# Masking the scores once instead of the running maxima in every batch

## The chip, the cores and the metric

The kernel runs on one core of a Trainium2 chip. The metric is the device time of one execution in microseconds (us); it is read from the median of several runs, and one further execution was recorded by the hardware profiler.

The engines are named as in the profile: PE (TensorE), DVE (VectorE), ACT (ScalarE), POOL (GpSimd) and SP (SyncE, which issues the transfers). Each has its own queue and works it off in order; they meet at semaphores.

## The reference

A block of gated cross attention in the form of mLSTM, followed by a quantised gated feed-forward net, over 16 batches of 256 positions by 256 features, with 4 heads of 64. The part that matters here is the attention:

```python
cs = jnp.cumsum(log_sigmoid(fg), axis=2)
log_D = where(ltr, cs - swapaxes(cs, 2, 3), -inf) + swapaxes(ig, 2, 3)     # ltr: lower triangle
max_log_D = jnp.max(log_D, axis=-1, keepdims=True)
D = jnp.exp(log_D - max_log_D)
qk = einsum('bhsd,bhtd->bhst', qh, kh) / sqrt(DH)
C = qk * D
normalizer = maximum(abs(sum(C, -1)), exp(-max_log_D))
h = einsum('bhst,bhtd->bhsd', C / (normalizer + 1e-6), vh)
h_norm = (h - mean(h)) * rsqrt(var(h) + 1e-5) * outnorm_scale              # over each head's 64
x = x + h_norm        # q is the layer norm of x; k and v are ctx
x = x + ffn(layernorm(x))
```

The kernel rewrites log_D - max_log_D as a[t] - runmax[s], where a[t] is the input gate less the running sum of the forget gates at key t, and runmax[s] is the running maximum of a up to query s. So D is exp(a[t] - runmax[s]) for t <= s and zero above. The factor 1/(normalizer + 1e-6) is never applied to h; the kernel adds 1e-5 (normalizer + 1e-6)^2 to the variance instead, which comes to the same after the norm.

## The kernel before, in words

**Stage 1 (0 to about 60 us).** For each batch DVE computes the layer norm's statistics and the normalised query (`stats`, `stats_join`, `norm_q`), POOL its reciprocal root (`rstd1`), PE transposes the query and computes the scores of key against query, and ACT copies them from PSUM into SBUF, scaled (`evac_scores`). The scores of all 16 batches stay in SBUF: per batch 4 heads by (256 queries for the first 128 keys, then 128 queries for the second 128 keys). Beside this DVE quantises the feed-forward weights in blocks.

**Between the stages (about 59 to 76 us).** DVE, ACT and PE compute a and the running maximum; the latter is written to memory, and SP later reads it back four heads at a time, broadcast to all 128 partitions (`load_max`, into `max_bc`, two buffers in turn). Then the weights are transposed on PE, scaled by ACT (`scale_weights`) and split by DVE into two 16-bit parts (`split_weights`: a cast and a subtraction, nine times).

**Stage 3 (about 76 to 220 us), the attention.** Each engine has a `step3(b, u)`, which calls its parts with a lag: the part with lag 2 works on batch b - 2. The first steps are written out, the others run in a loop of four batches. The order of the calls is the order on the engine's queue. Keys lie on partitions, queries on the free axis.

- POOL: `masks` (L548 and L550: two selects that put 1e30 where the key lies behind the query, into `max_hi` and `max_bc`), `v_means` (L540, copies the value's head mean into a column; PE's sum waits for it), `gain` (L567, power -0.5 of the head's variance), `rstd2` (L586), `output_scale` (L574), `residual` (L580).
- ACT: `decays_low`, exp(a - runmax) for the first 128 keys, which waits for `masks`; `norm2`, the second layer norm applied; `squares` (L733) of the centred heads; `decays_high` for the other keys; `evac_xnt`.
- DVE: `head_sums` (copies two columns per head out of PSUM), `shift2` (L1304), `normaliser_half` (L1238), `head_center` (L1230, reads PSUM, writes the centred heads), `normaliser` (L1245), `products` low (L1256, decay times score, 128x1024), `normaliser_eps` (L1250), `head_squares` (L1261), `head_variance` (L1266, which squares the normaliser, and L1269), `stats2_raw`, `products` high (L1256, 128x512), `stats2`, `stats2_eps`, `head_scale` (L1276), `max_xn` (from the sixth step on).
- PE: `weighted_sum` of a batch (its two halves wait for the two products), and the transposes of the normalised output.

The parts of one batch follow one another across steps: DVE's `head_variance` of batch n stands in step n + 2, POOL's `gain` of n in POOL's step n + 3, DVE's `head_scale` waits for `gain`, POOL's `output_scale` for `head_scale`, `residual` for `output_scale`.

**Stages 4 to 6 (about 220 to 498 us)** are the feed-forward net: gate and up projections, their scales, the product, and the down projection. The change touches nothing there.

The two lines in which masks and decays meet before the change:

```python
pool.affine_select(out=max_bc[s][:, :, 0:P], in_=max_bc[s][:, :, 0:P], compare_op=ALU.is_ge, fill=NEVER,
                   base=0, pattern=[[0, NH], [1, P]], channel_multiplier=-1).then_inc(masked, 1)
act.wait_ge(masked, n + 1)          # in decays_low
```

Of the kernel before, what the change touches and what calls it, by code (L numbers as in the profile page):

```python
# [29 lines left out]
P = 128  # L30
BATCH = 16
SEQ = 256
# [35 lines left out]
def bass_xattn_ffn(nc, x, ctx_nat, ctx_t, gate_w, gate_b, norm_scale, w_gate, w_up, w_down, out):  # L68
# [5 lines left out]
    with es:  # L74
        def sb(name, shape, dt=F32):
            return es.enter_context(nc.sbuf_tensor(name, shape, dt))
# [10 lines left out]
        def at(off, n):  # L87
            return arena[:, off:off + n]
# [33 lines left out]
        floor_n = sb("floor_n", [P, 2, HALVES * NH])  # L122
        floor_w = sb("floor_w", [P, 2, HALVES * NH])
        floor_w2 = sb("floor_w2", [P, 2, HALVES * NH])
# [29 lines left out]
        max_bc = [at(A_TMP + i * 1024, 1024).rearrange("p (h s) -> p h s", h=NH) for i in range(2)]  # L154
        max_hi = [at(A_TMP + 2048 + i * 512, 512).rearrange("p (h s) -> p h s", h=NH) for i in range(2)]
        decay = [at(A_TMP + 9216 + i * SCORES, SCORES) for i in range(2)]
# [21 lines left out]

        SX, INV_X, CG, SG, INV_G, SGK, CU, SU, INV_U, SGS, INV_GS, OUT_SCALE, SO, INV_O, CO, WMUL, WFAC, WP2, SGU = range(19)

# [67 lines left out]
        n_ready = sem("n_ready")  # L248
        w_ready = sem("w_ready")
        w2_ready = sem("w2_ready")  # L250
# [252 lines left out]
        def _(pool):  # L503
            pool.memset(ident[:, :], 0.0).then_inc(masks_zeroed, 1)
            pool.memset(tri[:, :], 1.0).then_inc(masks_zeroed, 1)
            pool.memset(ones[:, :], 1.0)
            pool.memset(minus_half[:, :], -0.5)
            pool.wait_ge(masks_zeroed, 1)
            pool.affine_select(out=ident[:, :], in_=ident[:, :], compare_op=ALU.not_equal, fill=1.0, base=0,
# [16 lines left out]
            pool.wait_ge(consts_loaded, 32)  # L526

            pool.wait_ge(gates_evac, GROUPS)
            pool.wait_ge(scores_ready, 2 * BATCH)
# [11 lines left out]

            def masks(n, v):

                s = v % 2
                loads = (n // 2 + 1) * 16 if isinstance(n, int) else max_count(v)
                pool.wait_ge(max_loaded[s], loads)
                apart(pool, loads)
                pool.affine_select(out=max_hi[s], in_=max_bc[s][:, :, P:SEQ], compare_op=ALU.is_ge, fill=NEVER, base=0,  # L548
                                   pattern=[[0, NH], [1, P]], channel_multiplier=-1)
                pool.affine_select(out=max_bc[s][:, :, 0:P], in_=max_bc[s][:, :, 0:P], compare_op=ALU.is_ge, fill=NEVER,  # L550
                                   base=0, pattern=[[0, NH], [1, P]], channel_multiplier=-1).then_inc(masked, 1)

            reg = [None]

            def v_count(v):


                return reg[0] * 32 if v == UNROLL - 1 else reg[0] * 32 + 32

            def max_count(v):  # L560
                return reg[0] * 32 + (v // 2 + 1) * 16

# [25 lines left out]
            def step3(b, u):  # L588
                lagging(masks, 0, b, u)
                lagging(v_means, 1, b, u)  # L590
                lagging(gain, 3, b, u)
                lagging(rstd2, 4, b, u)
                lagging(output_scale, 3, b, u)
                lagging(residual, 3, b, u)
# [42 lines left out]
        def _(act):  # L637
# [64 lines left out]
            def a_col(half, n, h):  # L702
                return a_nat[:, half, n * NH + h:n * NH + h + 1] if isinstance(n, int) else \
                    a_nat[:, half, bass.ds(n * NH + h, 1)]

            def decays_low(n, v):

                s = v % 2
                act.wait_ge(masked, n + 1)
                apart(act, n + 1)  # L710
                if due(n - 1):
                    act.wait_ge(pv_done, n - 1)
                    apart(act, n - 1)
                for h in range(NH):
                    last = act.activation(decay[s][:, place(h) * SEQ:(place(h) + 1) * SEQ], max_bc[s][:, h, :], ACT.Exp,  # L715
                                          bias=a_col(0, n, h), scale=-1.0)
                last.then_inc(exp_done, 1)

            def decays_high(n, v):

                s = v % 2
                for h in range(NH):
                    last = act.activation(decay[s][:, NH * SEQ + place(h) * P:NH * SEQ + (place(h) + 1) * P], max_hi[s][:, h, :], ACT.Exp,
                                          bias=a_col(1, n, h), scale=-1.0)
                last.then_inc(exp_done, 1)

            def squares(n, v):
                act.wait_ge(head_ready, n + 1)
                apart(act, n + 1)
                if due(n):  # L730
                    act.wait_ge(ssq_ready, n)
                    apart(act, n)
                act.activation(square, head[v % 2], ACT.Square).then_inc(sq_ready, 1)  # L733

            def norm2(n, v):
# [22 lines left out]

            over_batches(act, step3, 0, 2)
            norm2(BATCH - 4, 0)  # L760
# [305 lines left out]
        def _(dve):  # L1066
# [179 lines left out]

            def normaliser_eps(n, v):
                s = v % 2
                dve.wait_ge(n_ready, n + 1)
                dve.tensor_scalar(floor_w[:, s, :], floor_n[:, s, :], NORM_EPS, LN_EPS ** 0.5, ALU.add, ALU.mult).then_inc(w_ready, 1)  # L1250

            def products(n, v, half):
                off, size = ((0, NH * SEQ), (NH * SEQ, NH * P))[half]
                part = decay[v % 2][:, off:off + size]
                dve.wait_ge(exp_done, 2 * n + (half + 1))
                dve.tensor_tensor(part, part, scores_of(n, off, size), ALU.mult).then_inc(c_ready, 1)  # L1256

# [5 lines left out]
            def head_variance(n, v):  # L1263
                s = v % 2
                dve.wait_ge(w_ready, n + 1)
                dve.tensor_tensor(floor_w2[:, s, :], floor_w[:, s, :], floor_w[:, s, :], ALU.mult).then_inc(w2_ready, 1)  # L1266
                dve.wait_ge(ssq_ready, n + 1)
                dve.wait_ge(w2_ready, n + 1)
                dve.scalar_tensor_tensor(head_var[:, s, :], sumsq[:, s, :], 1.0 / DH, floor_w2[:, s, :],  # L1269
                                         ALU.mult, ALU.add).then_inc(var_ready, 1)  # L1270
# [41 lines left out]
            def step3(b, u):  # L1312
                lagging(head_sums, 2, b, u)
                lagging(shift2, 4, b, u)
                lagging(normaliser_half, 2, b, u)
                lagging(head_center, 2, b, u)
                lagging(normaliser, 2, b, u)
                lagging(lambda n, v: products(n, v, 0), 0, b, u)
                lagging(normaliser_eps, 2, b, u)
                lagging(head_squares, 2, b, u)  # L1320
# [11 lines left out]
            def center_all(n, v, between=None):  # L1332
                head_sums(n, v)
                if between:
                    between()
                normaliser_half(n, v)
                head_center(n, v)
                normaliser(n, v)
                normaliser_eps(n, v)

# [271 lines left out]
```

## Time and profile before

| | |
|---|---|
| median of three runs | 500.91 us (499.59 to 501.03) |
| the profiled execution, its own time | 499.68 us |
| its span in the trace | 497.9 us |
| busy: DVE, PE, ACT, POOL | 389.5, 354.9, 305.0, 228.5 us |
| granted TensorE clock, mean | 0.767 of full speed |

The shares of busy time are means over stages with different limits. The change lies in the end of stage 1, the stretch between the stages and stage 3, so these have to be read by themselves: in the order of time, engine beside engine. In a timeline an instruction's time runs from its start on the engine to its end, so a short operation that shows a long time was held up while it ran.

### The profile page before, as it was taken

The page shows a single profiled execution, that of the slowest core. Times are in us where ns is not written, and L with a number is a line of the kernel's source. Part 1 is how long each engine was busy: PE and PEld are TensorE (multiplying, and loading weights), DVE is VectorE, ACT ScalarE, POOL GpSimd, SP SyncE. Part 2 cuts the span into 40 slices and gives each one's busy share as a digit, 9 for nine tenths or more (in the row PEclk, how much of TensorE's full clock was granted, in tenths as well). Part 3 has the DMA queues.
Part 4 walks back from the last instruction along what each step waited for, and adds up shares of the span by engine and source line. Part 5 has one row for each costly group of instructions (what it writes and reads, how often), then busy time and mean ns, then how long its engine had stood idle before and what let it go on. Part 6 is the DMA issues. An engine that isn't in the chain of part 4 may idle for free.

```text
span 497.9 us, 7279 instructions
## 1 busy us (share of the span) xinstructions
PE 354.9 (71%) x2108; PEld 249.5 (50%) x2108; DVE 389.5 (78%) x730; ACT 305.0 (61%) x432; POOL 228.5 (46%) x191
## 2 busy tenths in 40 slices
PE   2998867878777869149999999999500000599997
PEld 2776647868676768124444443333100000388886
DVE  5999387899999999844566459999997888756551
ACT  1676766565656463344545479999939997524220
POOL 4433123898899998400000027777757775000000
PEclk9999975555555555559999999999855555699999
DMA  8940062464335420100000003530323300224342
GB/s 323 384 173 0 20 158 85 126 170 127 122 89 162 135 84 1 58 27 0 0 0 0 0 1 165 214 127 0 144 110 109 144 1 0 84 86 170 115 138 84
DMA packets 27654, 48.98 MB, mean 98 GB/s; under 512 B 17968, under 2 KB 19696, under 8 KB 26096
## 3 DMA queue, kind: packets, MB, share of 16 engines
q1 hardware_dynamic: 27632, 48.73, 28.5%
q8 instruction: 9, 0.15, 0.1%
q14 instruction: 13, 0.11, 0.1%
HBM read 33.98 MB, written 14.75 MB: 98 GB/s over the span
## 4 chain that ended last, share of the span: by engine, by line
DVE 33%; PE 31%; ACT 15%; issue 11%; POOL 6%; DMA 1%; DVEq 1%; SPq 0%; ACTq 0%; POOLq 0%
PE psum L1012 15%; PE psum L1045 13%; POOL head_gain L567 5%; ACT arena L800 5%; ACT arena L826 4%; DVE umax L1414 4%; DVE gsmax L1439 3%; DVE arena L1256 3%; DVE floor_n L1245 2%; DVE wg_area L1444 2%; DVE sumsq L1261 2%; DVE bn_raw L1092 2%; DVE xmax L1310 2%; ACT arena L805 1%; DVE arena L1109 1%
## 5 line engine op out<-in xcount | busy, mean ns | idle before, releaser
L613 POOL TENSOR_TENSOR arena<-arena,wg_area 128x1024 int32 x24 | 56.8, 2366 | 100.3 <-DVE wg_area L1444 100.3
L976 PE MATMUL psum<-arena 128*128 128x66 f32 x256 | 68.9, 424 | 24.6 <-POOL arena L540 18.8
L976 PEld LDWEIGHTS psum<-arena 128*128 128x128 f32 x256 | 61.7, 331 | 29.9 <-issue 26.7
L1012 PE MATMUL psum<-arena,wu_parts 128*128 (+1 forms) x288 | 65.9, 380 | 4.3 <-ACT arena L797 3.5
L1045 PE MATMUL psum<-wd_parts,arena 128*128 128x256 f16 x576 | 64.5, 276 | 4.4 <-DVE arena L1557 4.4
L1012 PE MATMUL psum<-arena,wg_area 128*128 (+1 forms) x288 | 64.2, 387 | 3.3 <-DVE arena L1399 3.3
L1045 PEld LDWEIGHTS psum<-wd_parts,arena 128*128 128x128 f16 x576 | 57.0, 99 | 12.0 <-issue 4.7
L863 PE MATMUL psum<-ident,red 128*128 128x128 f32 x6 | 2.5, 410 | 70.5 <-DVE red L1377 54.0
L1407 DVE TENSOR_REDUCE gmax<-arena (+1 forms) x24 | 29.3, 1220 | 27.5 <-ACT arena L784 27.5
L1012 PEld LDWEIGHTS psum<-arena,wu_parts 128*128 128x128 f16 x288 | 27.0, 98 | 42.6 <-ACT arena L797 9.2
L1012 PEld LDWEIGHTS psum<-arena,wg_area 128*128 128x128 f16 x288 | 28.5, 99 | 38.8 <-issue 6.1
L784 ACT ACTIVATE arena<-psum 128x1024 f32 (+1 forms) x24 | 24.6, 1024 | 33.2 <-PE psum L1012 33.2
L743 ACT ACTIVATE arena<-arena,shift,rstd 128x256 f32<-128x256 f32 (+1 forms) x32 | 17.5, 593 | 42.2 <-DVE shift L1304 42.2
L851 ACT ACTIVATE arena<-arena,sc 128x1536 int16<-128x1536 int32 x15 | 22.9, 1569 | 32.4 <-DVE arena L1557 26.6
L626 POOL TENSOR_TENSOR arena<-arena 128x1024 int32<-128x1024 int32 (+1 forms) x15 | 35.6, 2392 | 15.4 <-ACT arena L800 9.4
L979 PE MATMUL psum<-arena 128*128 128x66 f32 x128 | 40.6, 421 | 0.0
L863 PEld LDWEIGHTS psum<-ident,red 128*128 128x128 f32 x6 | 1.0, 165 | 72.5 <-issue 58.3
L1566 DVE SCALAR_TENSOR_TENSOR arena<-psum,sc,arena 128x256 f32<-128x256 f32 x32 | 15.4, 482 | 27.8 <-PE psum L1045 27.2
L715 ACT ACTIVATE arena<-arena,a_nat 128x256 f32<-128x256 f32 x64 | 27.3, 497 | 14.4 <-POOL arena L550 9.4
L979 PEld LDWEIGHTS psum<-arena 128*128 128x128 f32 x128 | 35.0, 333 | 0.0
L800 ACT ACTIVATE arena<-arena,sc 128x1024 int32<-128x1024 f32 (+1 forms) x24 | 27.0, 1133 | 8.3 <-DVE sc L1474 8.3
L1502 DVE TENSOR_REDUCE omax<-arena 128x1 f32<-128x1024 int32 (+1 forms) x24 | 28.4, 1211 | 4.3 <-POOL arena L626 4.2
(149 smaller groups left out, 821.9 us busy)
## 6 DMA issues: line engine op xcount, KB each, us to landing
arena<-running_max SPq DMA_DIRECT2D x16, 512.0 KB, 3.8
up_spill<-arena SPq DMA_DIRECT2D x4, 1536.0 KB, 5.1
arena<-up_spill SPq DMA_DIRECT2D x4, 1536.0 KB, 6.6
arena<-x SPq DMA_DIRECT2D x8, 512.0 KB, 6.1
arena<-ctx_t SPq DMA_DIRECT2D x4, 1024.0 KB, 7.6
arena<-ctx_nat SPq DMA_DIRECT2D x16, 256.0 KB, 4.9
x_spill<-arena SPq DMA_DIRECT2D x8, 512.0 KB, 2.7
arena<-x_spill SPq DMA_DIRECT2D x8, 512.0 KB, 4.1
```

The lines of the kernel that those rows point to most:

```text
L567: pool.tensor_tensor(head_gain[:, s, :], head_var[:, s, :], minus_half[:, :], ALU.pow).then_inc(gain_ready, 1)
L613: pool.tensor_tensor(int_pair(c, j), int_pair(c, j), sigq[j], ALU.mult).then_inc(gs_ready, 1)
L626: pool.tensor_tensor(int_pair(up_slot, j), int_pair(gate_slot, j), int_pair(up_slot, j), ALU.mult).then_inc(o_rest, 1)
L715: last = act.activation(decay[s][:, place(h) * SEQ:(place(h) + 1) * SEQ], max_bc[s][:, h, :], ACT.Exp, bias=a_col(0, n, h), scale=-1.0)
L784: act.activation(slot_pair(slot, j), bank_pair[j], ACT.Copy).then_inc(evac_sem, 1)
L800: act.activation(int_pair(slot, j), slot_pair(slot, j), ACT.Copy, scale=col(INV_U)).then_inc(uq_ready, 1)
L976: last = pe.matmul(o, decay[s][:, place(h) * SEQ + half * P:place(h) * SEQ + (half + 1) * P], v_aug[v // PAIR][:, v % PAIR, 0, h, :], star ...
L979: last = pe.matmul(o, decay[s][:, NH * SEQ + place(h) * P:NH * SEQ + (place(h) + 1) * P], v_aug[v // PAIR][:, v % PAIR, 1, h, :], start=Fa ...
L1012: last = pe.matmul(bank[ft][:, :], parts[:, wp, k, ft * P:(ft + 1) * P], chunk_xq(c, xp, k), start=(n == 0 and k == 0), stop=(n == 2 and k ...
L1045: last = pe.matmul(bank[t][:, 0:HID], o_parts[v][:, o:o + P], wd_parts[:, wp, k, :], start=(q == 0 and k == 0), stop=(q == 2 and k == FT - 1))
L1407: dve.tensor_reduce(dst, slot_pair(slot_of(c), j), AX.X, ALU.max, apply_absolute_value=True).then_inc(done, 1)
L1502: dve.tensor_reduce(dst, int_pair(slot, j), AX.X, ALU.max, apply_absolute_value=True).then_inc(omax_done, 1)
```

## The change

Before, the maxima of every batch are masked by POOL before ACT takes the exponential, so that the decays above the diagonal come out as zero. After, POOL masks the scores themselves, with zeros, once: 32 selects (16 batches, two blocks of 128 keys by 4 x 128 queries) that stand on POOL's queue right behind `rstd1`, before its first work of stage 3. ACT then takes the exponential of the unmasked maxima as soon as they are loaded. Above the diagonal that may be greater than one, even infinite, so DVE's product first clamps the factor at one: `tensor_tensor` becomes `scalar_tensor_tensor` with minimum and multiplication. DVE's product also waits for the selects.

The second part: the shift by 1e-6, the factor and the square of the normaliser, two small DVE operations (`normaliser_eps` and the first line of `head_variance`), become one ACT activation behind the squares of the heads. For this DVE's order changes: `normaliser_half` moves ahead of `shift2`, and `normaliser` ahead of `head_center`. ACT's first eight steps are written out instead of four, since ACT now counts loads in its loop.

```diff
@@ POOL
+            pool.memset(col(W_SHIFT), NORM_EPS * LN_EPS ** 0.5)
...
             over_batches(pool, lambda b, u: lagging(rstd1, 0, b, u))
             pool.wait_ge(consts_loaded, 32)
 
+            for n in range(BATCH):
+                for half in range(HALVES):
+                    block = scores_of(n, half * NH * SEQ, NH * (SEQ, P)[half]).rearrange("p (q s) -> p q s", q=NH)[:, :, 0:P]
+                    pool.wait_ge(scores_evac, n * 2 + (half + 1))
+                    pool.affine_select(out=block, in_=block, compare_op=ALU.is_ge, fill=0.0, base=0,
+                                       pattern=[[0, NH], [1, P]], channel_multiplier=-1).then_inc(masked, 1)
             pool.wait_ge(gates_evac, GROUPS)
...
-            def masks(n, v):
-
-                s = v % 2
-                loads = (n // 2 + 1) * 16 if isinstance(n, int) else max_count(v)
-                pool.wait_ge(max_loaded[s], loads)
-                apart(pool, loads)
-                pool.affine_select(out=max_hi[s], in_=max_bc[s][:, :, P:SEQ], compare_op=ALU.is_ge, fill=NEVER, base=0,
-                                   pattern=[[0, NH], [1, P]], channel_multiplier=-1)
-                pool.affine_select(out=max_bc[s][:, :, 0:P], in_=max_bc[s][:, :, 0:P], compare_op=ALU.is_ge, fill=NEVER,
-                                   base=0, pattern=[[0, NH], [1, P]], channel_multiplier=-1).then_inc(masked, 1)
...
             def step3(b, u):
-                lagging(masks, 0, b, u)
                 lagging(v_means, 1, b, u)
@@ ACT
             def decays_low(n, v):
 
                 s = v % 2
-                act.wait_ge(masked, n + 1)
-                apart(act, n + 1)
+                loads = (n // 2 + 1) * 16 if isinstance(n, int) else reg[0] * 32 + (v // 2 + 1) * 16
+                act.wait_ge(max_loaded[s], loads)
+                apart(act, loads)
...
                 act.activation(square, head[v % 2], ACT.Square).then_inc(sq_ready, 1)
+                act.activation(floor_w2[:, v % 2, :], floor_n[:, v % 2, :], ACT.Square,
+                               bias=col(W_SHIFT), scale=LN_EPS ** 0.5).then_inc(w2_ready, 1)
@@ DVE
-            def normaliser_eps(n, v):
-                s = v % 2
-                dve.wait_ge(n_ready, n + 1)
-                dve.tensor_scalar(floor_w[:, s, :], floor_n[:, s, :], NORM_EPS, LN_EPS ** 0.5, ALU.add, ALU.mult).then_inc(w_ready, 1)
-
             def products(n, v, half):
...
                 dve.wait_ge(exp_done, 2 * n + (half + 1))
-                dve.tensor_tensor(part, part, scores_of(n, off, size), ALU.mult).then_inc(c_ready, 1)
+                dve.wait_ge(masked, 2 * n + (half + 1))
+                apart(dve, n)
+                dve.scalar_tensor_tensor(part, part, 1.0, scores_of(n, off, size), ALU.min, ALU.mult).then_inc(c_ready, 1)
...
             def head_variance(n, v):
                 s = v % 2
-                dve.wait_ge(w_ready, n + 1)
-                dve.tensor_tensor(floor_w2[:, s, :], floor_w[:, s, :], floor_w[:, s, :], ALU.mult).then_inc(w2_ready, 1)
                 dve.wait_ge(ssq_ready, n + 1)
                 dve.wait_ge(w2_ready, n + 1)
...
             def step3(b, u):
                 lagging(head_sums, 2, b, u)
+                lagging(normaliser_half, 2, b, u)
                 lagging(shift2, 4, b, u)
-                lagging(normaliser_half, 2, b, u)
+                lagging(normaliser, 2, b, u)
                 lagging(head_center, 2, b, u)
-                lagging(normaliser, 2, b, u)
                 lagging(lambda n, v: products(n, v, 0), 0, b, u)
-                lagging(normaliser_eps, 2, b, u)
                 lagging(head_squares, 2, b, u)
@@ DVE, the last two batches
                 normaliser_half(n, v)
+                normaliser(n, v)
                 head_center(n, v)
-                normaliser(n, v)
-                normaliser_eps(n, v)
```

## Rows read from the trace of the kernel before

**Rows 1.** Busy time in the steps of stage 3: stretch, length, PE, PEld, DVE, ACT, POOL, clock, DMA.
```profile
95.60:194.10 98.50, 77.62 (x341) 71.26 (x340) 94.35 (x215) 58.59 (x142) 88.95 (x83) 0.50 0.40 116
```

**Rows 2.** Chain that ended last, whole kernel: start us, us, engine, output, line.
```profile
95.57 1.67 POOL head_gain L567
...
110.60 1.66 POOL head_gain L567
...
135.10 1.66 POOL head_gain L567
...
186.13 1.66 POOL head_gain L567
194.09 1.67 POOL head_gain L567
```

**Rows 3.** The same chain, one step of stage 3, 149 to 154 us.
```profile
149.34 1.14 DVE arena L1256
150.47 0.52 DVE floor_w L1250
151.00 0.58 DVE sumsq L1261
...
151.76 0.18 DVE head_var L1269
...
152.11 1.66 POOL head_gain L567
```

**Rows 4.** Timeline, the rest of that step: start us, us, engine, line, operation.
```profile
153.79 0.69 DVE L1276 TENSOR_TENSOR arena<-arena,head_gain 128x512 f32<-128x512 f32 x1 [0.17 <-POOL head_gain L567]
153.81 1.24 POOL L586 TENSOR_TENSOR rstd<-rstd,minus_half 128x2 f32<-128x2 f32 x1
...
155.01 1.26 POOL L574 TENSOR_TENSOR arena<-arena,scale_row 128x512 f32<-128x512 f32 x1
155.08 1.21 DVE L1304 SCALAR_TENSOR_TENSOR shift<-mean_var,rstd 128x2 f32<-128x2 f32 x1
...
156.56 1.27 POOL L580 TENSOR_TENSOR arena<-arena 128x512 f32 x1 [0.28 <-POOL arena L574]
...
156.89 0.95 DVE L1245 TENSOR_TENSOR floor_n<-floor_n,o_cols 128x8 f32<-128x8 f32 x1
157.59 0.62 ACT L733 ACTIVATE arena<-arena 128x512 f32<-128x512 f32 x1
...
157.77 1.71 POOL L548 TENSOR_SCALAR_AFFINE_SELECT arena<-arena 128x512 f32<-128x512 f32 x1
```

**Rows 5.** Timeline at the end of stage 3, a step without selects.
```profile
191.78 1.27 POOL L540 COPY arena<-gates 128x8 f32<-128x8 f32 x1
...
198.21 0.15 DVE L1238 SCALAR_TENSOR_TENSOR floor_n<-o_cols,floor_nat 128x8 f32<-128x8 f32 x1
...
198.35 1.27 POOL L580 TENSOR_TENSOR arena<-arena 128x512 f32<-128x512 f32 x1
```

**Rows 6.** Timeline, end of stage 1 and between the stages.
```profile
50.38 0.71 POOL L523 TENSOR_TENSOR rstd<-rstd,minus_half 128x2 f32<-128x2 f32 x1 [0.18 <-POOL rstd L520]
...
59.01 0.29 DVE L1181 TENSOR_TENSOR arena<-gates,gate_bias 128x128 f32<-128x128 f32 x1 [6.92 <-ACT gates L654]
...
61.64 0.29 DVE L1197 SCALAR_TENSOR_TENSOR arena<-arena 128x128 f32<-128x128 f32 x1
...
70.69 0.42 DVE L1174 CAST wu_parts<-arena 128x512 f16<-128x512 f32 x1
...
71.75 0.86 DVE L1174 CAST wd_parts<-arena 128x512 f16<-128x512 f32 x1
...
73.57 0.85 DVE L1174 CAST wd_parts<-arena 128x512 f16<-128x512 f32 x1
```

**Rows 7.** The second select's line and the product's line, over the kernel.
```profile
L550 POOL TENSOR_SCALAR_AFFINE_SELECT arena<-arena x16: 632/632/816, 72.3 to 184.9; 128x512 f32<-128x512 f32 x16
...
L1256 DVE TENSOR_TENSOR arena<-arena x32: 668/951/1226, 76.4 to 194.7; 128x1024 f32<-128x1024 f32 x16, 128x512 f32<-128x512 f32 x16
```

More of the change, by code:

```diff
@@ L122, in bass_xattn_ffn @@
         floor_n = sb("floor_n", [P, 2, HALVES * NH])
-        floor_w = sb("floor_w", [P, 2, HALVES * NH])
         floor_w2 = sb("floor_w2", [P, 2, HALVES * NH])
@@ L154, in bass_xattn_ffn @@
         max_bc = [at(A_TMP + i * 1024, 1024).rearrange("p (h s) -> p h s", h=NH) for i in range(2)]
-        max_hi = [at(A_TMP + 2048 + i * 512, 512).rearrange("p (h s) -> p h s", h=NH) for i in range(2)]
         decay = [at(A_TMP + 9216 + i * SCORES, SCORES) for i in range(2)]
@@ L176, in bass_xattn_ffn @@
         x_res = at(A_X, BATCH * HALVES * HID)
-        SX, INV_X, CG, SG, INV_G, SGK, CU, SU, INV_U, SGS, INV_GS, OUT_SCALE, SO, INV_O, CO, WMUL, WFAC, WP2, SGU = range(19)
+        SX, INV_X, CG, SG, INV_G, SGK, CU, SU, INV_U, SGS, INV_GS, OUT_SCALE, SO, INV_O, CO, WMUL, WFAC, WP2, SGU, W_SHIFT = range(20)
         def col(i):
@@ L248, in bass_xattn_ffn @@
         n_ready = sem("n_ready")
-        w_ready = sem("w_ready")
         w2_ready = sem("w2_ready")
@@ L558, in v_count @@
                 return reg[0] * 32 if v == UNROLL - 1 else reg[0] * 32 + 32
-            def max_count(v):
-                return reg[0] * 32 + (v // 2 + 1) * 16
             def gain(n, v):
@@ L704, in a_col @@
                     a_nat[:, half, bass.ds(n * NH + h, 1)]
+            reg = [None]
             def decays_low(n, v):
                 s = v % 2
-                act.wait_ge(masked, n + 1)
-                apart(act, n + 1)
+                loads = (n // 2 + 1) * 16 if isinstance(n, int) else reg[0] * 32 + (v // 2 + 1) * 16
+                act.wait_ge(max_loaded[s], loads)
+                apart(act, loads)
                 if due(n - 1):
@@ L722, in decays_high @@
                 for h in range(NH):
-                    last = act.activation(decay[s][:, NH * SEQ + place(h) * P:NH * SEQ + (place(h) + 1) * P], max_hi[s][:, h, :], ACT.Exp,
+                    last = act.activation(decay[s][:, NH * SEQ + place(h) * P:NH * SEQ + (place(h) + 1) * P], max_bc[s][:, h, P:SEQ], ACT.Exp,
                                           bias=a_col(1, n, h), scale=-1.0)
@@ L757, in step3 @@
                 lagging(evac_xnt, 5, b, u)
-            over_batches(act, step3, 0, 2)
+            for b in range(2 * UNROLL):
+                step3(b, b % UNROLL)
+            with act.Fori(2, BATCH // UNROLL) as it:
+                reg[0] = it
+                for u in range(UNROLL):
+                    step3(it * UNROLL + u, u)
             norm2(BATCH - 4, 0)
```

## The prediction

> **What bounds the kernel now.** The table in front gives DVE the most busy time, but the change touches 51 to 220 us, so I read that stretch by itself: first the busy times by stretch, then the chain of waits through stage 3, then the timeline of one step, engine beside engine.
>
> From 95.6 to 194.1 us DVE is busy for 94.35 and POOL for 88.95 of 98.5 us, PE for 77.6, ACT for 58.6 [rows 1]. Two engines at 96 and 90% that feed each other set the pace; PE and ACT do not. The chain shows it: `gain` on POOL comes back once per step, 12 steps from 95.57 to 194.09. The first two last 7.51 each, the next three 8.17, the next six (135.10 to 186.13) 8.51, the last, which has no selects any more, 7.96 [rows 2].
>
> The timeline says what the busy time hides. `shift2`, 16 numbers wide in two columns, takes 1.21 us: it begins at 155.08 and ends at 156.29, when POOL's `output_scale` ends (155.01 + 1.26). `normaliser` (128x8) lasts until 157.84, and POOL's `residual` until 157.83 [rows 4]. In the other direction the first select, 0.63 alone [rows 7], takes 1.71 while the low product runs [rows 4]; 1.14 [rows 3] + 0.6 is that. So a DVE operation with two inputs in SBUF and a POOL operation that reads SBUF exclude each other, whole instructions at a time. `head_center`, which reads PSUM, runs during `residual`. The loop of a step is therefore not one of data alone: gain, rstd2 (held by `head_scale`, below), output_scale, residual, low product (let in when residual ends), `normaliser_eps` (0.52 of the chain: it waits for the first select), head squares, variance, gain [rows 3, 4].
>
> **Part by part: what is gone from a step.** I add up the loop without selects and without the two small DVE operations. From the start of `gain` to that of `rstd2` 1.70 (152.11 to 153.81), to `output_scale` 1.20, to `residual` 1.55, its length 1.27 [rows 3, 4]; then the low product 1.14, the head squares 0.58, then 0.10 to the variance (0.18 now, from 151.58 to 151.76, of which I give half to the square that goes), and 0.35 from the variance's start to `gain` (151.76 to 152.11) [rows 3]. The sum is 7.89. That step lasts 8.51 now; the difference, 0.62, is `normaliser_eps` with its wait for the select (0.52) and the square (about 0.1). The 7.96 of the last step [rows 2] is the same sum measured without selects and with both small operations.
>
> The selects themselves give back less than the 1.26 us that they occupy POOL, because the chain leaves POOL there: `v_means` takes the first select's place and is held behind the product just so. The step without selects shows that copy at 1.27 us [rows 5].
>
> In the three steps before the loops begin, `rstd2` starts just ahead of `head_scale` and is not held. The same power takes 0.71 in stage 1 [rows 6] against 1.24 [rows 4]; less some 0.2 of waiting for `head_scale`, I take 0.37 off: 7.5 instead of 8.17. The first two steps stay at 7.5: they run at this sum already. Steps: 3 x 0.66 + 6 x 0.62 + 0.1 = **5.9 us** gained. If the reordering shifted some overlaps the other way, half of it; if POOL's freed time let the product in ahead of `residual`, up to 9.
>
> **The new order on DVE.** `normaliser` moves ahead of `head_center`. Between the end of `output_scale` (156.27) and the start of `residual` (156.56) DVE has 0.29 us in which nothing holds it [rows 4]. `normaliser_half`, held like `shift2` now, ends at about 156.29; `normaliser` needs its result (0.04 to 0.1 later, the gap to the variance being 0.1) and would start at 156.33 to 156.39, ahead of `residual` by 0.2. Then `head_center` (not held; 0.69, as `head_scale` of the same 128x512 [rows 4]) is done at about 157.1, before `residual` ends. Cost nothing; without that cover 0.69 per step, the whole gain. In the last steps POOL's code is written out and the gap is smaller: there `normaliser_half` runs from 198.21 to 198.36 and `residual` starts at 198.35 [rows 5]. There I expect `normaliser` to come too late, so `head_center` moves behind `residual`, some 0.9 later; less what the small operations give back, **+0.5** at the end of stage 3 (0 to 0.9).
>
> **The selects in their new place.** POOL is free at 51.1 (50.38 + 0.71) [rows 6]. 32 selects at 0.63, started some 0.6 apart, are 19 us. By 59.0, while DVE waits anyway (6.92 idle), 13 are done. The other 19 run against DVE's chain to the running maximum and against the weight splits. What that costs a split is in the trace, since the first batches' selects run beside the last splits now: the cast starts every 1.06 us (70.69 to 71.75) without selects, every 1.82 with them (71.75 to 73.57), and the cast itself takes 0.86 instead of 0.42 [rows 6]. That is one select between any two operations, 0.38 lost for each.
> From 59.0 to the scan some four operations on the chain have two SBUF inputs (the first at 59.01, the one at 61.64 [rows 6]); each meets a select halfway, 0.25 on average, 1.0 in all. The small operations on one column between them may each be held too: 1.2 more; no row shows one beside a select, so 0 to 1.2. About 7 or 8 selects are then left for the splits: 8 x 0.38 = 3.0, less the four that stand there now (1.5). So 1.0 to 2.2, plus 1.5 (fewer are left if more was spent before, so the sum moves little): **+2.9 us** (1.5 to 4). Nothing covers it: DVE works through the splits without pause and goes straight into the first product, and ACT's `scale_weights` waits for the splits. PE's first sum and `v_means` move along; POOL ends its selects at some 73 us (51.1 + 19 + about 3 held by DVE), before the first product (76.4 now [rows 7]), so the new wait on them is free.
>
> **Equal in cost.** The wait for the loaded maxima moves from POOL to ACT; the transfer is issued more than a step ahead and POOL, nearly always busy, starts its select without waiting for it [rows 4]. ACT's new square of 128x8 (0.2 to 0.3, by its neighbour of 0.62 for 128x512 [rows 4]) ends at about 158.5, the variance needs it at 159.7. The product as `scalar_tensor_tensor`: the one of that kind with two f32 inputs in SBUF takes 0.29 for 128x128, as the plain `tensor_tensor` of 128x128 does [rows 6]; so 0 for it.
>
> The Trainium skill, "Vector Engine (DVE) Microarchitecture Reference", section "Points that are easy to get wrong", says otherwise: a scalar_tensor_tensor with two SBUF sources that are not bf16 runs at half throughput. The row of 0.29 does not show that. By that rule the time would be rival 3's.
>
> **Sum.** -5.9 + 2.9 + 0.5 = -2.5 us. From the profiled 499.68 that makes 497.2; the median of the runs stands 1.2 above the profiled run, so I forecast **498.4 us** against 500.91.
>
> **Rivals.**
> 1. The front costs little or the loop closes up further: if the selects slip between DVE's operations (1 instead of 2.9), or the product overtakes `residual`, the sum is -4.4 to -7: about 495. For it: POOL is off the chain until 71 us now. Against: one select between any two operations, above.
> 2. `normaliser` loses its race to `residual` in every step. Then `head_center` and the product follow 0.69 later, 7.89 becomes 8.58, and the loop gains nothing: +2.9 + 0.5 + 0.3 = 504.6. It decides at 0.29 us after `output_scale` ends; the margin is 0.2. Against it only this margin.
> 3. The clamped product streams at half the rate. The two shapes differ by 512 numbers and 0.56 us [rows 7], so 1.1 and 0.55 more per batch. DVE, busy without pause, passes about 1.4 of it on: 7.89 + 1.4 = 9.3 in 10 steps, 14 more, and 498.4 becomes about 513. Against: the 0.29.
> 4. It doesn't do what it says: ACT's square comes late, and the variance waits for ACT where it waited for the select. It needs ACT 1.2 us later than now; then a step keeps some 8.2 and the kernel 501.
>
> **How the numbers follow.** Chances: forecast 0.58 (its own range 496.0 to 500.8), rival 1 0.18, rival 2 0.14, rival 3 0.04, rival 4 0.06. 0.3% (1.5 us) is about what a measurement of this kernel tells from no change. Of the forecast's 0.58, 0.45 lie below 499.4, 0.12 between, 0.01 above. Faster: 0.45 + 0.18 = 0.63; within: 0.12 + 0.06 = 0.18; slower: 0.01 + 0.14 + 0.04 = 0.19. The range leaves out rivals 2 and 3, and the far end of rival 1: 494.0 to 502.5.
>
> **What would show it.** Intervals of `gain` of 7.5 to 7.9 (right), 8.5 (rival 2, with the centred heads behind `residual`); the low product directly behind `residual`, 1.14 long (2.2 in rival 3); casts of 0.86 from about 66 us on and the first product at some 79.4 instead of 76.5; `v_means` of 1.27; variance behind the head squares, not behind ACT. The prediction fails if the DVE operations up to 66 us are not held, or if the order in the 0.29 us turns.

## The result, and the profile after

The changed kernel takes 493.85 us in the median of four runs (492.45 to 494.42) against 500.46 (499.59 to 501.03; four runs here, three in the table in front): the ratio is 0.9865, 95% interval 0.9839 to 0.9892, so 6.6 us faster. The forecast was 498.4 with 494.0 to 502.5; the direction is right, the size is not, and the time lies just under the range.

The profiled run of the changed kernel took 493.80 us, its span is 492.1 against 497.9. The chain of waits, whole kernel, gives the start of `gain` in each step (start us, us, engine, output, line):

```profile
79.01 1.24 DVE arena L1252
...
89.68 2.03 POOL head_gain L557
...
97.20 1.66 POOL head_gain L557
...
112.09 1.66 POOL head_gain L557
...
134.39 1.66 POOL head_gain L557
...
179.14 1.66 POOL head_gain L557
...
186.50 1.66 POOL head_gain L557
```

Twelve steps from 97.20 to 186.50 take 89.30 us where they took 98.52 [rows 2]: 7.43 to 7.47 each and 7.36 the last one, in the stretch that took 7.51 as in those that took 8.17 and 8.51. The timeline of one step in the loop, POOL and then the DVE instructions at stake:

```profile
149.30 1.65 POOL L557 TENSOR_TENSOR head_gain<-head_var,minus_half 128x8 f32<-128x8 f32 x1 [0.92 <-DVE head_var L1263]
150.97 0.70 POOL L576 TENSOR_TENSOR rstd<-rstd,minus_half 128x2 f32<-128x2 f32 x1
151.89 1.27 POOL L564 TENSOR_TENSOR arena<-arena,scale_row 128x512 f32<-128x512 f32 x1 [0.22 <-DVE arena L1270]
153.44 1.27 POOL L570 TENSOR_TENSOR arena<-arena 128x512 f32 x1 [0.28 <-POOL arena L564]
154.64 1.20 POOL L544 COPY arena<-gates 128x8 f32 x1
...
148.96 0.17 DVE L1263 SCALAR_TENSOR_TENSOR head_var<-sumsq,floor_w 128x8 f32<-128x8 f32 x1
149.09 0.75 DVE L1278 BATCH_NORM_STATS2 bn_raw<-arena 128x6 f32 x2
...
150.63 0.17 DVE L1292 TENSOR_SCALAR rstd<-mean_var 128x2 f32<-128x2 f32 x1
150.99 0.72 DVE L1270 TENSOR_TENSOR arena<-arena,head_gain 128x512 f32<-128x512 f32 x1 [0.19 <-POOL head_gain L557]
...
152.53 0.65 DVE L1237 SCALAR_TENSOR_TENSOR floor_n<-o_cols,floor_nat 128x8 f32<-128x8 f32 x1
...
153.21 0.17 DVE L1244 TENSOR_TENSOR floor_n<-floor_n,o_cols 128x8 f32<-128x8 f32 x1
153.29 0.69 DVE L1229 TENSOR_TENSOR arena<-psum,o_cols 128x512 f32<-128x512 f32 x1
153.90 1.88 DVE L1252 SCALAR_TENSOR_TENSOR arena<-arena 128x1024 f32<-128x1024 f32 x1
```

Beside [rows 4] the reader is to see two lines. `rstd2` (L576) starts at 150.97, 0.02 ahead of `head_scale` (L1270), and lasts 0.70; before, it started at 153.81, 0.02 behind `head_scale` at 153.79, and lasted 1.24. And `normaliser` (L1244) gets in before `residual` (L570) starts at 153.44, as forecast, and the low product (L1252) waits out `residual` (to 154.71) and ends at 155.78.

Between the stages, the selects and the weight splits (timeline):

```profile
51.18 21.70 POOL L530 TENSOR_SCALAR_AFFINE_SELECT arena<-arena 128x512 f32<-128x512 f32 x32
...
59.13 0.62 DVE L1180 TENSOR_TENSOR arena<-gates,gate_bias 128x128 f32<-128x128 f32 x1 [6.28 <-ACT gates L643]
...
61.12 0.15 DVE L1187 TENSOR_SCALAR sc<-sc 128x1 f32<-128x1 f32 x1
...
62.09 0.70 DVE L1196 SCALAR_TENSOR_TENSOR arena<-arena 128x128 f32<-128x128 f32 x1 [0.36 <-ACT arena L681]
...
69.72 0.85 DVE L1173 CAST wg_area<-arena 128x512 f16<-128x512 f32 x1
...
71.53 0.85 DVE L1173 CAST wu_parts<-arena 128x512 f16<-128x512 f32 x1
...
74.40 0.42 DVE L1173 CAST wu_parts<-arena 128x512 f16<-128x512 f32 x1
```

The selects run from 51.18 to 72.88 without a pause. The two 128x128 operations that took 0.29 [rows 6] take 0.62 and 0.70 beside them, casts 0.65 to 0.85 until the selects are through. The small operation on one column stays at 0.15. The first product starts at 79.01 instead of 76.4 [rows 7].

Where the 5.8 us of the span came from, by starts in the two traces: to the first `gain` +2.35 (89.68; it was 87.33), to the second one -0.72 (7.52 for 8.24), twelve steps -9.22, from the last of these to the scale of x +0.45 (24.23 us for 23.78); that makes -7.14. The feed-forward net gives 1.3 back: its first chain of 300 matmuls takes 67.60 instead of 66.74 us and the last one, 576, 64.89 instead of 64.48. The busy times by stretch show both (columns: length, PE, PEld, DVE, ACT, POOL, granted clock, DMA, GB/s). Before, PE starts the first chain at 220.83 and the last at 429.83; after, at 213.69 and 423.57:

```profile
223.00:225.00 2.00, 2.00 (x7) 0.70 (x6) 0.46 (x1) 0.00 (x0) 0.00 (x0) 0.61 0.00 0
...
431.00:433.00 2.00, 2.00 (x12) 1.39 (x10) 1.78 (x4) 1.85 (x3) 0.00 (x0) 0.55 0.00 0
```
```profile
217.00:219.00 2.00, 2.00 (x6) 0.73 (x5) 0.00 (x0) 0.00 (x0) 0.00 (x0) 0.50 0.00 0
219.00:221.00 2.00, 2.00 (x10) 0.87 (x9) 0.63 (x1) 1.02 (x1) 0.00 (x0) 0.96 0.00 0
...
427.00:429.00 2.00, 2.00 (x18) 1.71 (x17) 1.06 (x2) 2.00 (x2) 0.00 (x0) 0.91 0.00 0
```

The granted clock stands at 0.5 (1.2 GHz) when each of them begins. A mean of 0.61 over 223 to 225 puts the rise to 2.4 GHz at 224.56, 3.73 us behind the start; 0.96 over 219 to 221 puts it at 219.16, 5.47 behind. The 1.7 us more at half clock cost half of that. In the last chain the rise comes 2.97 and 3.79 behind the start, 0.8 us more, and half of that is the 0.41.

This 1.3 is not shown to be a cost of the change. From the net's first matmul to the end of the span the trace of the kernel before takes 277.1 us, the least of the 14 traces of this case; the other 13 take 277.6 to 278.6, two of them the kernel before with a small edit in stage 3 (277.6 and 277.8), the changed kernel 278.4. What the change itself does is the 7.14 ahead of the net.

### The profile page after: what moved, and what is told of

The parts are those of the page before. It is cut to its first block, busy times and chain, and to the rows that moved or that the text cites. A ratio compares the mean times of both kernels' runs of the same rounds, so it can differ in the third digit from the quotient of the medians.

```text
span 492.1 us, 7249 instructions
## 1 busy us (share of the span) xinstructions
PE 359.8 (73%) x2108; PEld 250.6 (51%) x2108; DVE 381.9 (78%) x698; ACT 306.9 (62%) x448; POOL 224.8 (46%) x192
## 4 chain that ended last, share of the span: by engine, by line
PE 32%; DVE 32%; ACT 15%; issue 11%; POOL 5%; DMA 1%; DVEq 1%; SPq 0%; ACTq 0%; POOLq 0%
PE psum L1011 15%; PE psum L1044 13%; POOL head_gain L557 5%; ACT arena L799 5%; DVE arena L1252 4%; ACT arena L825 4%; DVE umax L1406 4%; DVE gsmax L1431 3%; DVE sumsq L1257 2%; DVE wg_area L1436 2%; DVE xmax L1304 2%; DVE floor_n L1237 2%; ACT arena L804 1%; PE psum L910 1%; ACT wg_area L811 1%
## 5 line engine op out<-in xcount | busy, mean ns | idle before, releaser
L975 PE MATMUL psum<-arena 128*128 128x66 f32 x256 | 71.6, 427 | 7.4 <-DVE arena L1252 3.9
L557 POOL TENSOR_TENSOR head_gain<-head_var,minus_half 128x8 f32<-128x8 f32 x16 | 27.1, 1694 | 31.5 <-DVE head_var L1263 31.5
L978 PE MATMUL psum<-arena 128*128 128x66 f32 x128 | 40.6, 421 | 0.0
L1252 DVE SCALAR_TENSOR_TENSOR arena<-arena 128x1024 f32<-128x1024 f32 (+1 forms) x32 | 39.0, 1221 | 1.8 <-ACT arena L707 1.8
```

The costliest lines, as they stand in the source:

```text
L557: pool.tensor_tensor(head_gain[:, s, :], head_var[:, s, :], minus_half[:, :], ALU.pow).then_inc(gain_ready, 1)
L975: last = pe.matmul(o, decay[s][:, place(h) * SEQ + half * P:place(h) * SEQ + (half + 1) * P], v_aug[v // PAIR][:, v % PAIR, 0, h, :], star ...
L978: last = pe.matmul(o, decay[s][:, NH * SEQ + place(h) * P:NH * SEQ + (place(h) + 1) * P], v_aug[v // PAIR][:, v % PAIR, 1, h, :], start=Fa ...
L1252: dve.scalar_tensor_tensor(part, part, 1.0, scores_of(n, off, size), ALU.min, ALU.mult).then_inc(c_ready, 1)
```

## The experiments

Theory A, formed on the two traces: the surplus over the forecast is the order of `rstd2` and `head_scale`. Both start as `gain` ends; where `head_scale` starts first it holds `rstd2`, which then ends 0.54 later, and of that 0.3 reaches the step. Rivals: POOL has become free of the selects and the order is beside the point (B); the selects cost other than forecast (C); the new order on DVE gains by itself (D). Times are medians; ratios are to the kernel before as it ran beside each group of runs (medians 500.52 to 500.97), with their 95% interval; steps are intervals of `gain` in the loops.

**One part at a time.** The run with masks alone takes the changed kernel and puts the two small DVE operations and the old order back; the run with the normaliser alone puts ACT's square and the new order into the kernel before.

```diff
 masks alone, against the changed kernel:
+                lagging(normaliser_eps, 2, b, u)
...
+                dve.tensor_tensor(floor_w2[:, s, :], floor_w[:, s, :], floor_w[:, s, :], ALU.mult)
...
-                act.activation(floor_w2[:, v % 2, :], floor_n[:, v % 2, :], ACT.Square, ...)
...
 and the order on DVE as it was
 normaliser alone, against the kernel before: the same lines the other way round
```

> Only the first part of the change: selects on the scores once, clamped product, ACT waiting for the loads; the normaliser's small operations and their order stay as they were. Theory A (the surplus over the forecast comes from rstd2 on POOL starting about 0.02 us ahead of head_scale on DVE, so that it takes 0.70 instead of 1.24 us and every step in the loop is 0.44 shorter): where the two small DVE operations are back, the step grows by 0.2 to 0.3, to 7.7 if rstd2 still starts first (kernel about 496.5) or 8.1 if head_scale starts first (about 499). Rival B (the surplus comes from POOL's selects being gone, whatever the order of those two): 7.45 a step and 494 with masks alone, the normaliser brings nothing.

Measured: 498.66 us, ratio 0.9953 (0.9937 to 0.9969), steps 8.07 in the loop, 7.73 in the three ahead of it, `rstd2` 1.24. Theory A's second case to the figure; rival B's 494 is out.

> Only the second part: ACT squares the shifted normaliser, the small DVE operations go and the order on DVE changes; the maxima are masked per batch as before. Theory A: the variance is now held by the second select where normaliser_eps was held by the first one, so a step is 8.3 (kernel about 499) with rstd2 behind head_scale, 7.9 (about 495.5) ahead of it. Rival B: the selects still keep POOL busy, no change, 500 to 501.

Measured: 494.48 us, 0.9871 (0.9843 to 0.99), steps 7.74, `rstd2` 0.70. Rival B is out here too. The step is shorter than the 7.9 that I had expected. The timeline of this run shows what I named, the variance held by the second select:

```profile
156.23 0.63 POOL L551 TENSOR_SCALAR_AFFINE_SELECT arena<-arena 128x512 f32<-128x512 f32 x1
156.81 0.19 POOL L541 COPY arena<-gates 128x8 f32 x1
157.07 1.65 POOL L568 TENSOR_TENSOR head_gain<-head_var,minus_half 128x8 f32<-128x8 f32 x1
...
156.41 0.47 DVE L1265 SCALAR_TENSOR_TENSOR head_var<-sumsq,floor_w 128x8 f32<-128x8 f32 x1
```

The variance waits until the select is over (156.86) and ends at 156.88; the copy behind the select (L541) is done before `gain` starts.

**The order of rstd2 and head_scale.** Five runs move the start of `rstd2`: four by increments of a semaphore that nobody waits for, one by the order on DVE.

```diff
 rstd2 late, in the changed kernel:
                 pool.wait_ge(rstd2_eps, n + 1)
                 apart(pool, n + 1)
+                for _ in range(6):
+                    pool.sem_inc(passed, 1)
```

> The changed kernel with six increments of a semaphore that nobody waits for between rstd2's wait and its start, 0.2 to 0.3 us of POOL's queue in which POOL computes nothing. Theory A: rstd2 now starts behind head_scale and shows 1.2 us instead of 0.70, the steps 7.9 instead of 7.45, in up to 12 steps: 498 to 499. Rival B: the start of rstd2 by 0.2 later is all that is paid, at most 0.2 a step: 494 to 496, and rstd2 stays at 0.70.

Measured: 498.46 us, 0.9949 (0.9935 to 0.9964), steps 7.77, but `rstd2` at 0.79. The increments delay it by 0.47, more than meant, so it starts when `head_scale` is nearly through. It ends where a held one would (154.92, 2.93 behind `gain`); so it shows that the step there follows the end of `rstd2`, and doesn't tell who has to start first.

```diff
 stats2 ahead of the high product, in the kernel before:
+                lagging(stats2, 3, b, u)
+                lagging(stats2_eps, 3, b, u)
                 lagging(lambda n, v: products(n, v, 1), 0, b, u)
-                lagging(stats2, 3, b, u)
-                lagging(stats2_eps, 3, b, u)
```

> The kernel before, with one edit: stats2 and stats2_eps stand ahead of the high product instead of behind it on DVE, so rstd2's input is ready some 0.6 us earlier. Theory A: rstd2 starts ahead of head_scale in the loop too, 0.70 instead of 1.24, and the six steps of 8.51 become about 8.1: 498. Rival B: no change, 500 to 501.

Measured: 498.84 us, 0.9968 (0.9956 to 0.9981), steps 8.27 to 8.30, `rstd2` 0.84. That is 0.21 to 0.24 a step less, not 0.4: `rstd2` starts first (153.50), but the high product, now behind the statistics, runs until 153.78, so that `rstd2` takes 0.84 and `head_scale` starts 0.13 later. `output_scale` (154.56) comes behind the end of `head_scale` at 154.39.

Both change more than who starts first, so finer edits followed, of one increment each. (`apart` is such an increment; it stands on the queue in the loops alone.)

```diff
 one increment more, in the changed kernel:
                 apart(pool, n + 1)
+                pool.sem_inc(passed, 1)
 one increment less, in the kernel before, and in the run with masks alone:
                 pool.wait_ge(rstd2_eps, n + 1)
-                apart(pool, n + 1)
```

> The changed kernel with one increment of a semaphore that nobody waits for ahead of rstd2. Six of them moved rstd2 by 0.47 us, so one moves it by some 0.08, past head_scale's start (which is 0.02 behind it now). Theory A (who starts first decides): in the loop rstd2 shows 1.2 instead of 0.70 and a step takes 7.77 instead of 7.45, 0.32 for 0.08: 8 steps, 496.4. In the steps before DVE's loop the margin is 0.07, so either way there. Rival B (rstd2 is paid by its own delay alone): 0.08 a step, 494.5, rstd2 at 0.70.

Measured: 497.25 us, 0.9938 (0.9916 to 0.996), steps 7.77, `rstd2` 1.18 in the loop and 1.24 ahead of it. The timeline:

```profile
151.52 1.65 POOL L557 TENSOR_TENSOR head_gain<-head_var,minus_half 128x8 f32<-128x8 f32 x1 [0.92 <-DVE head_var L1264]
153.27 1.18 POOL L577 TENSOR_TENSOR rstd<-rstd,minus_half 128x2 f32<-128x2 f32 x1
...
153.20 0.69 DVE L1271 TENSOR_TENSOR arena<-arena,head_gain 128x512 f32<-128x512 f32 x1 [0.19 <-POOL head_gain L557]
```

One increment moves the start of `rstd2` from 1.67 to 1.75 behind `gain`, past `head_scale`, and each step pays 0.32 for 0.08. Rival B's 0.08 a step is out. The steps ahead of the loop, of which I was not sure, turn too; hence 3.4 us and not 2.6 against the changed kernel. At the net's first matmul the two traces lie 4.3 us apart (218.00 against 213.69).

> The kernel before, less the one increment that stands between rstd2's wait and its start on POOL. Nothing that computes is changed. Theory A: rstd2 starts at the end of gain, ahead of head_scale, 0.70 instead of 1.24, and the six or seven steps of 8.51 become 8.17 like the three steps before the loop: 2.0 to 2.4 less, 498.4. Rival B: no more than 0.08 a step, 500.4.

Measured: 497.84 us, 0.9943 (0.9922 to 0.9965), all steps of the loop 8.17, `rstd2` 0.70:

```profile
151.44 1.65 POOL L567 TENSOR_TENSOR head_gain<-head_var,minus_half 128x8 f32<-128x8 f32 x1 [0.39 <-DVE head_var L1268]
153.06 0.70 POOL L585 TENSOR_TENSOR rstd<-rstd,minus_half 128x2 f32<-128x2 f32 x1
...
153.13 0.69 DVE L1275 TENSOR_TENSOR arena<-arena,head_gain 128x512 f32<-128x512 f32 x1 [0.17 <-POOL head_gain L567]
```

A kernel that computes the same, with one queue entry less in each step of the loop, is 3.0 us faster in the median (95% interval 1.8 to 3.9); the steps account for 2.3 of it (first matmul of the net at 218.50 instead of 220.83).

> The run with the masks alone, less the same increment. Theory A: its loop steps go from 8.07 to 7.73, where its steps ahead of the loop are; 498.7 less 7 x 0.34 = 496.3. What is then left to the changed kernel's 493.9 is the two small operations on DVE (0.28 a step). Rival B: 498.5.

Measured: 495.93 us, 0.9901 (0.9878 to 0.9924), steps 7.73, `rstd2` 0.70. As theory A has it.

**The cost of the selects.** One run leaves them out (its output lacks the mask):

```diff
-                    pool.affine_select(out=block, in_=block, ...).then_inc(masked, 1)      # all 32
-                dve.wait_ge(masked, 2 * n + (half + 1))
```

> The changed kernel without any mask: the 32 selects and the product's wait for them are left out, so keys behind the query count too (part of the computation is missing). Theory A (the selects cost the stretch between the stages 2.3 to 2.6 us, by holding DVE's operations one by one, and nothing later): 491.4, first product at about 76.4 us, casts of 0.42, steps still 7.45. Rival C (they cost nothing there that isn't hidden, or cost the loop something too): 494, or under 490.

Measured: 489.81 us, 0.9783 (0.9754 to 0.9811), first product at 75.20, casts of 0.42, steps 7.45. 4.0 us less than the changed kernel, not 2.4: I had set the time against the kernel before, whose own four selects beside the splits (1.2 us, 76.4 less 75.2) are gone here as well. As a time that is what rival C had for a cost in the loop (under 490), but the steps of 7.45 rule that out: the place is right, and nothing is paid in the loop.

```diff
 selects split, in the changed kernel: batches 0 to 12 where all were, and behind v_means of the fourth step
+            pool.wait_ge(c_ready, 2)
+            score_masks(range(13, BATCH))
 and for the last two batches (second run of the two):
                 normaliser_half(n, v)
-                normaliser(n, v)
                 head_center(n, v)
+                normaliser(n, v)
 and ACT's square of these two batches waits for normaliser
```

> The changed kernel with the selects of the last three batches (6 of 32) moved behind the first batch's product, into the stretch in which POOL waits for the first variance. Theory A: of the nine weight splits about three pairs fewer meet a select, 6 x 0.37 = 2.2 less: first product at 77 us, 491.7. The six selects beside the first steps cost 0 to 0.5. Rival C: they are only moved, 494.

Measured: 491.43 us, 0.9813 (0.9785 to 0.9841), first product at 77.47. As expected.

> As the run with the split selects, and for the last two batches normaliser stands behind head_center again, ACT's square waits for it. The normaliser of batch 14 was held 1.24 us behind the residual, and head_center with it. Theory A: 0.5 to 1.0 less than the run with split selects: 491. Rival: ACT's square then comes that much later and the variance waits for it: no difference.

Measured: 490.04 us, 0.978 (0.9751 to 0.981). The interval of `gain` from batch 13 to 14 falls from 7.39 to 6.42, which is where `normaliser` no longer holds up `head_center`. Another 0.4 is the first `gain`, at 87.72 for 88.14, which this edit does not touch. It has the lowest median of the versions that compute the whole; the next run lies within its spread (488.57 to 490.93).

> As the run with split selects and the last batches' order, with five batches' selects (10) behind the first product instead of three batches' (6). Theory A: four selects fewer meet the weight splits, up to 1.5 less there (first product at 76.0), but the ten last until about 88 and meet head_sums to head_squares of batch 0 from 85 on, 0.25 to 0.5 each for three operations: between no change and 1 us less, 489.5. Rival: they only move the cost, 490 to 491.

Measured: 490.41 us, 0.9799 (0.9779 to 0.9818). The first product comes at 76.32, 0.7 earlier than in the run before, but little is left of it: the first `gain` is at 87.56 against 87.72, and in the last step of the loop `rstd2` falls behind `head_scale` (1.25, a step of 7.66).

**The order on DVE.**

```diff
-                lagging(normaliser_half, 2, b, u)
                 lagging(shift2, 4, b, u)
-                lagging(normaliser, 2, b, u)
+                lagging(normaliser_half, 2, b, u)
                 lagging(head_center, 2, b, u)
+                lagging(normaliser, 2, b, u)
 and ACT's square waits for normaliser
```

> The changed kernel with DVE's order in the steps as before (shift2, normaliser_half, head_center, normaliser), ACT's square waiting for normaliser. Theory A: in both orders the low product starts when residual ends, so the step stays 7.45 and the kernel 493 to 495. Rival D (the new order brings part of the gain, by letting head_center run beside residual only when normaliser is out of the way): 0.2 to 0.7 a step more, 496 to 502.

Measured: 493.22 us, 0.9854 (0.9827 to 0.9881), steps 7.50 to 7.54 from the fourth on, the first three 7.59, 6.32 and 7.85. The same as the changed kernel within what is measured; rival D is out. The new order takes 0.05 to 0.09 off a later step and adds 0.64 to the first three together (22.40 for 21.76). In both orders the low product waits for `residual`.

## Why the prediction was wrong

**Direction and place: right.** The gain is in the steps of stage 3, the loss between the stages and at the end of stage 3, and `v_means` (1.20) takes the selects' place behind the product.

**The step that failed** is in the sum of the step: I took from the start of `gain` to `rstd2` 1.70 and to `output_scale` another 1.20 over from [rows 4], that is, `rstd2` held by `head_scale`, and kept it for the loop. I had seen that it was not held in the steps ahead of the loop and priced that at 0.37, but took the order in the loop for fixed. It hung on 0.02 us. In the changed kernel `rstd2` starts first and is off the path: `output_scale` waits for `head_scale` and starts 2.59 behind the start of `gain` (149.30 to 151.89), not 2.90. With `rstd2` held the changed kernel's step is 7.77 (the run with one increment), 0.12 under my 7.89; without, 7.45. The flip is worth 3.4 us in the changed kernel, by the medians of that run, and 3.0 in the kernel before. Without it, the changed kernel would stand at 497.25, 1.2 under the forecast. Two sums of the prediction are off by a little: the terms of its 5.9 for the steps give 5.8, and its 0.37 is 0.33 by its own terms (1.24 less 0.71 less 0.2); the flip measured 0.32 and 0.34 a step.

Why the order turned, the runs show only in part. It turns with the normaliser's half of the change and not with the masks. In the loop `stats2_raw` starts 0.15 or 0.16 after the variance where the two small operations stand on DVE (the kernel before, masks alone) and 0.13 or 0.14 in the changed kernel. The input of `rstd2` is complete 1.52 after `gain` starts in the lines of the kernel before, 1.50 (150.63 + 0.17 - 149.30) in those above. The timeline of the step in [rows 3], DVE alone:

```profile
151.92 0.75 DVE L1284 BATCH_NORM_STATS2 bn_raw<-arena 128x6 f32 x2
152.59 0.68 DVE L1256 TENSOR_TENSOR arena<-arena 128x512 f32<-128x512 f32 x1
...
153.46 0.17 DVE L1298 TENSOR_SCALAR rstd<-mean_var 128x2 f32<-128x2 f32 x1
```

What in DVE's queue makes these 0.02 us was not tried, so the cause of the flip's coming with the change stays open; that the flip sets the step is shown.

**The number of rival 1 came, its reasons did not.** The 6.6 us lie between its -4.4 and -7 (a far end that its terms don't give: they make -5.6, or -7.5 together). But the front cost 2.6 and not 1, and the low product still waits for `residual`; a loop that closes up because `rstd2` gets in first was not among its conditions. That it fits is luck.

**What is left, by parts.** With `rstd2` first in each: the kernel before 8.17 a step (497.84 us), masks alone 7.73 (495.93), both 7.45 (493.85); the normaliser alone 7.74 (494.48). So either part takes about 0.43 off a step and the second one to come 0.28 more. That they don't add up fits the trace of the normaliser alone, where the select holds the variance only in part (0.47 for 0.17); no run was made for that. On the kernel's time the masks bring less than their steps, since the 32 selects cost 4.0 us before stage 3.

**Between the stages: the size about right.** Forecast +2.9, measured +2.6 at the first product. The terms: the way to the scan +1.1 (forecast 1.0 to 2.2; the low end, since the operations on one column were not held), the splits +1.5 (forecast 1.5).

**The race of normaliser: as forecast.** It starts at 153.21 in the gap of 0.28 in the loop, so rival 2 did not come. In the last batches' written-out part it is late, as forecast, and is held as long as `residual` runs; the end of stage 3 costs +0.45 (forecast +0.5):

```profile
190.33 1.27 POOL L570 TENSOR_TENSOR arena<-arena 128x512 f32<-128x512 f32 x1
190.38 1.24 DVE L1244 TENSOR_TENSOR floor_n<-floor_n,o_cols 128x8 f32<-128x8 f32 x1
```

**The clamp: as forecast.** The shortest high product lasts 0.67 as before [rows 7]. The halved rate of rival 3, which the Trainium skill's "Vector Engine (DVE) Microarchitecture Reference", section "Points that are easy to get wrong", gives for scalar_tensor_tensor with two SBUF sources that are not bf16, does not show in this trace, with two f32 sources.

**Not in the forecast:** the first step (-0.72, left out of the sum), and the feed-forward net (+1.3 between the two traces), where the clock rose later behind the start. Why it did was not tried, and the 14 traces don't show it to be a cost of the change.

## What to carry to other kernels

Where an operation of one engine holds up one of another, as `head_scale` does `rstd2`, a step's time can depend on who starts first, and two instructions that start at the end of the same third one can change places for 0.02 us. Before a sum is made from a timeline, look at the pairs that start within some 0.1 us of one another, and price the sum in both orders; the range then has two peaks. And give such a pair a margin on purpose: one queue entry less ahead of `rstd2` took 3.0 us off the kernel before, where the whole change took 6.6.

Work moved off a loop is not free where it lands (the 32 selects cost 4.0 us there): look for a stretch in which the other engine waits. Six of the 32 selects, moved from beside the weight splits to behind the first product, gave 2.4 us.

## What was not expected of the hardware

An instruction that does nothing but increment a semaphore cost POOL about 0.08 us between a wait and the next instruction (six of them 0.47), and this was enough to turn the order above. The power operation, though it reads SBUF, does not keep DVE out for its whole length: in the changed kernel `head_scale` starts 0.02 behind `rstd2` and lasts 0.72, against 0.69 when it starts first. In the other order `rstd2` takes 1.18 to 1.24 for 0.70. So here the hold costs one side 0.5 us and the other 0.03. The rule in the prediction, that a DVE operation with two inputs in SBUF and a POOL operation that reads SBUF exclude each other, was too wide there, and the trace of the kernel before showed it: the high product (152.59, 0.68) runs inside `gain` (152.11 to 153.77 [rows 3]) at its usual length. It was too narrow on DVE's side: the casts, with one input, take 0.85 beside the selects and 0.42 without them.
